# Opening a sequence's tiles without products with zero states, and clamping the exponentials on GpSimd after the exponential

## The chip, the cores and the metric

The kernel runs on one core of a Trainium2 chip. The metric is the device time of one execution in microseconds (us), as a median of three runs. The engines are named as in the profile: PE is TensorE, with PEld its weight loads, DVE is VectorE, ACT is ScalarE, POOL is GpSimd and SP is SyncE, which here only issues DMAs.

## The reference, cut to what matters

Two layers run over two sequences of 1024 tokens of width 256. Layer 0 adds a gated scan and a feed-forward block that keeps the 102 largest of 1024 values in each row. Layer 1 adds a lookup-table feed-forward block and the attention that the change touches. That attention has 16 heads, 64 slots per head, and is causal:

```python
s = jnp.clip(hs @ Ws1.T @ Ws2.T + bs2, -32.0, 32.0)   # per head: T x 64
z = jax.lax.cumlogsumexp(s, axis=2); es = jnp.exp(s); enz = jnp.exp(-z)
A = where(mask, einsum('bhtd,bhjd->bhtj', q, k) * scale, 0)
ok = enz * einsum('bhtj,bhjm->bhtm', A, es)
qv = softmax(ok)
W2 = where(mask, einsum('bhtm,bhjm->bhtj', qv * enz, es), 0)
o = einsum('bhtj,bhjd->bhtd', W2, v)
```

Because it is causal, it can be computed tile by tile with three running sums per head: the sum of `es` (it gives `enz`), the sum of k times `es` (it gives `ok` of what lies before the tile), and the sum of `es` times v (it gives `o` of what lies before the tile). All three are zero where a sequence begins.

## The kernel before

The 2048 tokens are 16 tiles of 128 rows (`TILES`), 8 to a sequence (`SEQ_TILES`), so tiles 0 and 8 open a sequence. A long setup (scan, tables of weights, first half of layer 0 for tile 0) comes ahead of the tiles. Then every engine runs its own function `step(i, g)` for tile `i` and group `g`. A group is four heads, so a tile has four steps. `tiles` writes tile 0, 14 and 15 out and runs tiles 1 to 13 in one loop. The order of work on each engine is the order in which its `step` is written; there is no scheduler. Engines meet by semaphores: `unit(eng, sem, i, g)` waits until `sem` has been counted up for that tile and group.

A step is a software pipeline: in step (i, g) the scores of group g are computed (`now`), the projections and exponentials of the next group are made (`nxt`), the values of group g-1 (`prv`) and the output of group g-2 (`prv2`) are finished. Layer 0 of later tiles is spread over the same steps: on DVE the search for the 102 largest (`l0_top`: MAX8, line 1157, and MATCH_REPLACE8, line 1154, on 128x1024), on PE its products in steps g=0, 1 and 3. The lookup feed-forward adds PE work to steps g=0 and g=3.

These places are touched or spoken of:

- PE begins a step with eight transposes of the rotated q and k (line 668), which wait for POOL's rotation. Then, in bank 3, it multiplies `es` by the triangle `tri` and adds the carried sum `csum` through `last_row` (lines 676 and 677), transposes the probabilities of the group before (line 687), which wait for `g_pr` of POOL, and transposes `es` (line 692). Then come `A = q k` (line 708), the product of the transposed probabilities with `s_v` (line 734), the scores with `s_qk` (line 744), the new sums, and the projections. All products stand under line 514, the helper `mm`.
- ACT takes banks into SBUF (line 867), makes the softmax exponentials (1096), copies `o_sb`, then the values `v_sb` (1108), the exponentials `es` (1110), and the tanh of the gate (1115).
- DVE masks A (1485), takes the reciprocal of the sums (1490), masks W2 (1504), multiplies for the rotation (1447, 1448), adds to `s_qk` (1534) and `s_v` (1555), clamps the scores out of PSUM into `es` (1560), and takes the reciprocal of the softmax sums (1563). `renew` zeroes the states at tiles 0 and 8 (1427) and tests for that tile in the loop.
- POOL finishes the rotation (1720, 1721), then makes the probabilities (1730, 1733) and counts up `g_pr`, then multiplies by the gate (1742). In step g=1 it waits for DVE's `z_hid` (line 1165) before 1730.

Of the kernel before, what the change touches and what calls it, by code (L numbers as in the profile page):

```python
# [24 lines left out]
P = 128  # L25
# [18 lines left out]
CLAMP = 32.0  # L44
QK_SCALE = float(DK) ** -0.5
# [52 lines left out]
def build(nc, a, out):  # L98
    with ExitStack() as ctx:
# [121 lines left out]
        s_scale, s_bias, clip_hi, clip_lo, exp_scale = (scales[:, 23 + n:24 + n] for n in range(5))  # L221
# [109 lines left out]
        reset_qk = sem("reset_qk")  # L331
# [13 lines left out]
        v_sc = sem("v_sc")  # L345
# [45 lines left out]
        def tiles(eng, step):  # L391

            for g in range(GROUPS):
                step(0, g)
            with eng.Fori(1, TILES - 2) as i:
# [114 lines left out]
        def _(pe):  # L512
# [148 lines left out]
            def step(i, g):  # L661
                now, nxt, prv, prv2, tile1, tile2 = parts(i, g)
                n1, p1, p2 = (g + 1) % GROUPS, (g - 1) % GROUPS, (g - 2) % GROUPS
                if now:
# [52 lines left out]
                if prv:  # L717
# [5 lines left out]
                    for h in range(GH):  # L723
                        lo, q = (h % 2) * M, h // 2
                        mm(bank[:, 6 - h % 2, q * P:(q + 1) * P], esT[lo:lo + M, p1 % 2, q * P:(q + 1) * P], pT[lo:lo + M, q * P:(q + 1) * P], True, True)

                    unit(pe, v_s2, i, g - 1 - GROUPS)
                    if g == 1:
                        reached(pe, reset_v, i, 1, 1)
# [7 lines left out]
                def scores():  # L737
# [3 lines left out]
                    for h in range(GH):  # L741
                        s = (GH * g + h) * M
                        mm(bank[:, 4, h * M:(h + 1) * M], am[:, h * P:(h + 1) * P], es[:, g % 2, h * M:(h + 1) * M], True, False)
                        ins = mm(bank[:, 4, h * M:(h + 1) * M], qkT[:, h * P:(h + 1) * P], s_qk[:, s:s + M], False, True)
# [39 lines left out]
                if prv:  # L784

                    unit(pe, v_w2, i, g - 1)
                    for h in range(GH):
                        q, w = h // 2, slot(h) * P
                        ins = mm(bank[:, 6 + h % 2, 256 + q * P:256 + (q + 1) * P], wm[:, w:w + P], v_sb[:, p1 % 2, h * P:(h + 1) * P], False, q == 1)
# [45 lines left out]
                if g == 1:  # L835
# [9 lines left out]
                    if tile1:  # L845
                        unit(pe, v_sc, i, g + 1)
                        l0_out(i + 1)
# [17 lines left out]
        def _(act):  # L865
# [163 lines left out]
            act.wait_ge(v_scale, 18)  # L1029
# [10 lines left out]
            def step(i, g):  # L1040
# [85 lines left out]
        def _(dve):  # L1126
# [236 lines left out]
            for n in range(N_TOP - 1):  # L1363
# [6 lines left out]
                if n == LUT + 2:  # L1370
# [28 lines left out]
                    tt(clip_hi, s_scale, w_scales[:, 3:4], ALU.mult).then_inc(v_scale, 1)  # L1399
                    dve.wait_ge(v_scale, 16)  # L1400
                    ts(clip_lo, clip_hi, -CLAMP, None, ALU.mult).then_inc(v_scale, 1)
                    dve.wait_ge(v_scale, 17)
                    ts(clip_hi, clip_hi, CLAMP, None, ALU.mult).then_inc(v_scale, 1)
# [18 lines left out]

            def renew(i, states, done):

                def zero():
                    for x in states:
                        dve.memset(x, 0.0).then_inc(done, 1)
                if isinstance(i, int):
                    if i % SEQ_TILES == 0:
                        zero()  # L1430
                    else:
                        dve.sem_inc(done, len(states))
# [381 lines left out]
```

## Time and profile before

| | before |
|---|---|
| median of three runs | 1411.83 us (1410.36 to 1414.12) |
| the profiled execution | 1412.81 us |
| its span, first to last instruction | 1411.0 us |
| granted TensorE clock, mean of the span | 0.987 |
| PE busy | 1320.6 us, 94% |
| DVE busy | 1242.5 us, 88% |
| ACT busy | 651.7 us, 46% |
| POOL busy | 721.9 us, 51% |

The span and the profiled execution's time differ by 1.8 us, which lies outside the first and last instruction. Busy shares are means over stages with different limits: the setup takes the first 179 us, then the 16 tiles follow one another until about 1390 us, and a short tail ends at 1411 us. In the trace a step begins where PE's eight transposes of line 668 begin.

### The profile page before, as it was taken

What the parts mean: (1) busy time and instruction counts of PE and PEld (TensorE: products, weight loads), DVE (VectorE), ACT (ScalarE), POOL (GpSimd) and SP (SyncE); (2) the same over time, 40 slices, a digit from 0 to 9 for tenths busy, and PEclk for the clock granted to TensorE, in tenths of its full rate; (3) what the DMA queues carried; (4) which work ended last, traced back from release to release, by engine and by line L of the source; (5) the groups of instructions that cost most, each with busy time, mean ns of one, the idle gap of its engine ahead of it and who ended that gap; (6) DMA issues with size and microseconds to landing.
All of it is one profiled execution on the core that took longest, in us unless ns stands there. A gap on an engine that the chain in (4) does not pass through costs nothing.

```text
span 1411.0 us, 30385 instructions
## 1 busy us (share of the span) xinstructions
PE 1320.6 (94%) x10380; PEld 981.0 (70%) x10380; DVE 1242.5 (88%) x1907; ACT 651.7 (46%) x1916; POOL 721.9 (51%) x840
## 2 busy tenths in 40 slices
PE   4777579999999999999999999999999999999996
PEld 2332257777787877777777778787777777777875
DVE  7898998989898999999898989899999989897552
ACT  4356534444444444444444444454444444444453
POOL 4003645464545546555556454564655555645464
PEclk9899899999999999999999999999999999999998
DMA  9260000000000000000000000000000000000000
GB/s 304 93 213 1 8 1 9 2 13 1 5 6 4 7 4 7 4 7 0 11 0 11 0 4 7 4 7 4 7 1 10 0 11 0 7 1 5 2 5 4
DMA packets 20915, 27.87 MB, mean 20 GB/s; under 512 B 2854, under 2 KB 18906, under 8 KB 19852
## 3 DMA queue, kind: packets, MB, share of 16 engines
q1 hardware_dynamic: 20876, 27.36, 5.7%
q8 instruction: 23, 0.38, 0.1%
q14 instruction: 16, 0.13, 0.0%
HBM read 23.16 MB, written 4.19 MB: 19 GB/s over the span
## 4 chain that ended last, share of the span: by engine, by line
DVE 47%; PE 27%; issue 20%; ACT 3%; DVEq 2%; POOL 1%; DMA 1%; POOLq 0%; SPq 0%; ACTq 0%
PE bank L514 23%; DVE zbuf L1154 10%; DVE top L1157 9%; DVE arena L1448 4%; DVE arena L1490 3%; DVE arena L1504 2%; DVE arena L1447 1%; DVE arena L1560 1%; PE bank L668 1%; ACT arena L1096 1%; DVE arena L1537 1%; DVE arena L1485 1%; DVEq L80 1%; DVE s_qk L1534 1%; PE bank L537 1%
## 5 line engine op out<-in xcount | busy, mean ns | idle before, releaser
L867 ACT ACTIVATE arena<-bank 128x512 f32<-128x512 f32 (+3 forms) x400 | 230.5, 610 | 400.9 <-PE bank L781 323.2
L514 PE MATMUL bank<-arena 128*128 128x128 f32 (+3 forms) x3072 | 391.0, 283 | 3.0 <-DVE arena L1485 1.1
L514 PE MATMUL bank<-w_f,x_f 128*128 128x512 f16 x1536 | 357.8, 381 | 7.5 <-POOL w_f L1657 2.4
L514 PEld LDWEIGHTS bank<-arena 128*128 128x128 f32 (+2 forms) x3072 | 327.7, 181 | 35.4 <-ACT arena L867 5.5
L514 PEld LDWEIGHTS bank<-w_f,x_f 128*128 128x128 f16 x1536 | 147.1, 99 | 170.1 <-ACT arena L867 10.8
L1157 DVE MAX8 top<-zbuf 128x8 f32<-128x1024 f32 x208 | 254.0, 1221 | 9.6 <-DVE zbuf L1154 2.3
L1154 DVE MATCH_REPLACE8 zbuf<-top,zbuf 128x1024 f32<-128x1024 f32 x192 | 232.2, 1209 | 0.2
L1720 POOL TENSOR_TENSOR arena<-arena 128x512 f32<-128x512 f32 x64 | 81.8, 1277 | 255.9 <-DVE arena L1448 254.4
L1490 DVE RECIPROCAL arena<-csum 128x256 f32<-128x256 f32 x64 | 111.4, 1740 | 0.0
L1096 ACT ACTIVATE arena<-arena,small 128x64 f32<-128x64 f32 x256 | 85.5, 337 | 47.2 <-DVE small L1539 47.2
L514 PE MATMUL bank<-s_qk,arena 128*128 128x64 f32 x512 | 99.0, 275 | 0.0
L514 PE MATMUL bank<-wo,arena 128*128 128x256 f16 x768 | 96.2, 276 | 1.1 <-ACT arena L867 1.1
L1702 POOL TENSOR_SCALAR small<-small 128x4 f32<-128x4 f32 x64 | 12.4, 194 | 163.0 <-ACT arena L1068 161.6
L1730 POOL TENSOR_TENSOR arena<-arena 128x256 f32<-128x256 f32 x64 | 46.8, 731 | 90.6 <-DVE zbuf L1165 48.2
L1447 DVE TENSOR_TENSOR arena<-bank,rope_now 128x1024 f32<-128x1024 f32 x64 | 77.4, 1210 | 14.3 <-PE bank L514 12.5
L514 PEld LDWEIGHTS bank<-wo,arena 128*128 128x128 f16 x768 | 70.4, 98 | 20.0 <-issue 10.8
L1721 POOL TENSOR_TENSOR arena<-arena 128x512 f32<-128x512 f32 x64 | 81.5, 1274 | 0.0
L514 PEld LDWEIGHTS bank<-s_qk,arena 128*128 128x128 f32 x512 | 77.7, 192 | 0.0
L1448 DVE TENSOR_TENSOR arena<-bank,rope_now 128x1024 f32<-128x1024 f32 x64 | 77.7, 1214 | 0.0
L1714 POOL TENSOR_TENSOR og_part<-arena,og_part 128x512 f16<-128x512 f32 x64 | 74.2, 1159 | 5.1
L1068 ACT ACTIVATE arena<-arena 128x128 f32<-128x128 f32 x256 | 75.9, 315 | 0.0
L514 PE MATMUL bank<-x_f,w_lut 128*128 128x128 f16 (+1 forms) x1152 | 73.1, 219 | 0.0
(244 smaller groups left out, 2378.2 us busy)
## 6 DMA issues: line engine op xcount, KB each, us to landing
wo<-in_u SPq DMA_DIRECT2D x4, 512.0 KB, 5.9
x_in<-in_u SPq DMA_DIRECT2D x16, 128.0 KB, 2.0
w_f<-in_wqT SPq DMA_DIRECT2D x2, 1024.0 KB, 6.0
w_f<-in_wvT SPq DMA_DIRECT2D x2, 1024.0 KB, 10.0
arena<-in_wkT SPq DMA_DIRECT2D x2, 1024.0 KB, 4.8
xy_scratch<-wo SPq DMA_DIRECT2D x4, 512.0 KB, 10.7
wo<-in_woT SPq DMA_DIRECT2D x1, 2048.0 KB, 8.2
xy_in<-xy_scratch SPq DMA_DIRECT2D x16, 128.0 KB, 2.0
```

The lines of the kernel that those rows point to most:

```text
L514: return pe.matmul(o, lhsT, rhs, start=start, stop=stop)
L867: return act.activation(o, i_, ACT.Copy, scale=scale)
L1068: act.activation(t1[:, w * P:(w + 1) * P], o_sb[:, w * P:(w + 1) * P], ACT.Square, accum_out=small[:, 4, w:w + 1]).then_inc(c_o, 1)
L1096: act.activation(x, x, ACT.Exp, bias=small[:, 0, h:h + 1], scale=-1.0, accum_out=small[:, 1, h:h + 1]).then_inc(c_soft, 1)
L1154: dve.match_replace(out=zw, in_to_replace=top8[:, r % 2, :], in_values=src, imm_value=LOW).then_inc(z_top, 1)
L1157: dve.max(out=top8[:, r % 2, :], in_=src).then_inc(z_top, 1)
L1447: tt(t1.rearrange("p (h a m) -> p h a m", a=2, m=64), v, cos, ALU.mult).then_inc(v_rope, 1)
L1448: tt(t2.rearrange("p (h a m) -> p h a m", a=2, m=64), v[:, :, ::-1, :], sin, ALU.mult).then_inc(v_rope, 1)
L1490: dve.reciprocal(enz, csum[:, g * 256:(g + 1) * 256]).then_inc(v_enz, 1)
L1714: tt(og_part[:, 1, :], o_gated, og_part[:, 0, :], ALU.subtract).then_inc(g_og, 1)
L1720: tt(half(qk, 0), half(t1, 0), half(t2, 0), ALU.subtract).then_inc(g_rope, 1)
L1721: tt(half(qk, 1), half(t1, 1), half(t2, 1), ALU.add).then_inc(g_rope, 1)
```

## The change

Four things are done.

1. At tiles 0 and 8 the products with states that are zero are left out on PE: the product with `csum` (4 a tile), those with `s_qk` (16 a tile) and those with `s_v` (12 a tile, in steps g=1 to 3; in step g=0 the group is still one of the tile before). DVE writes the new states there by a copy and not by an addition. The zeroing of `s_qk` and `csum` is gone; of `s_v` only the last group's quarter is zeroed (128x256), in steps (0, 1) and (8, 1).
2. Since tile 8 must differ, `tiles` writes it out: tile 0, a loop over tiles 1 to 7, tile 8, a loop over 9 to 13, tiles 14 and 15. The test in the loop is gone.
3. The clamp moves behind the exponential. ACT takes the exponential straight from PSUM, and POOL clamps the result between exp(-32) and exp(32) in SBUF, between the rotation and the probabilities. DVE's clamp out of PSUM is gone. PE now waits for POOL (`g_es`) and not for ACT (`c_es`) before the product with `tri`.
4. On ACT the exponential stands ahead of the copy of `v_sb`, where it stood behind it.

```diff
             for first in range(0, TILES, SEQ_TILES):
                 for g in range(GROUPS):
-                    step(i, g)
+                    step(first, g)
+                with eng.Fori(first + 1, min(first + SEQ_TILES, TILES - 2)) as i:
+                    for g in range(GROUPS):
+                        step(i, g)
...
+        def opens(i):
+            return isinstance(i, int) and i < TILES and i % SEQ_TILES == 0
...  (PE)
+                state = not (opens(i) and g > 0)
-                    unit(pe, c_es, i, g)
-                    if g == 0:
-                        reached(pe, reset_qk, i, 2, 2)
+                    unit(pe, g_es, i, g)
-                    mm(bank[:, 3, 0:256], tri[:], es[:, g % 2, :], True, False)
-                    mm(bank[:, 3, 0:256], last_row[:], csum[:, g * 256:(g + 1) * 256], False, True).then_inc(p_cs, 1)
+                    ins = mm(bank[:, 3, 0:256], tri[:], es[:, g % 2, :], True, opens(i))
+                    if not opens(i):
+                        ins = mm(bank[:, 3, 0:256], last_row[:], csum[:, g * 256:(g + 1) * 256], False, True)
+                    ins.then_inc(p_cs, 1)
...
-                    for h in range(GH):
+                    for h in range(GH if state else 0):
                         lo, q = (h % 2) * M, h // 2
                         ins = mm(bank[:, 6 + h % 2, 256 + q * P:256 + (q + 1) * P], pT[lo:lo + M, q * P:(q + 1) * P], s_v[lo:lo + M, 2 * p1 + q, :], q == 0, False)
...
-                        ins = mm(bank[:, 4, h * M:(h + 1) * M], qkT[:, h * P:(h + 1) * P], s_qk[:, s:s + M], False, True)
+                        if not opens(i):
+                            ins = mm(bank[:, 4, h * M:(h + 1) * M], qkT[:, h * P:(h + 1) * P], s_qk[:, s:s + M], False, True)
...  (ACT)
+                    unit(act, p_s, i, g + 1)
+                    unit(act, p_s2, i, g - 1)
+                    act.activation(es[:, (g + 1) % 2, :], bank[:, 3, 0:256], ACT.Exp, scale=exp_scale).then_inc(c_es, 1)
                     unit(act, p_v, i, g + 1)
                     unit(act, p_s2, i, g - 1)
                     act.activation(v_sb[:, (g + 1) % 2, :], bank[:, 4, :], ACT.Copy, scale=unscale).then_inc(c_v, 1)
-                    unit(act, v_sc, i, g + 1)
-                    act.activation(es[:, (g + 1) % 2, :], es[:, (g + 1) % 2, :], ACT.Exp, scale=exp_scale).then_inc(c_es, 1)
...  (DVE)
-                    reached(dve, p_ok, i, GROUPS, GROUPS)
-                    reached(dve, c_cs, i, GROUPS, GROUPS)
-                    renew(i + 1, [s_qk[:], csum[:]], reset_qk)
...
-                if nxt:
-                    unit(dve, p_s, i, g + 1)
-                    unit(dve, c_es, i, g)
-                    unit(dve, p_s2, i, g - 1)
-                    ts(es[:, (g + 1) % 2, :], bank[:, 3, 0:256], clip_lo, clip_hi, ALU.max, ALU.min).then_inc(v_sc, 1)
...
-                if g == 0 and now:
-                    reached(dve, v_s2, i, GROUPS, 0)
-                    renew(i, [s_v[:]], reset_v)
...  (POOL)
+                if nxt:
+                    unit(pool, c_es, i, g + 1)
+                    apart(pool)
+                    x = es[:, (g + 1) % 2, :]
+                    ts(x, x, ES_MIN, ES_MAX, ALU.max, ALU.min).then_inc(g_es, 1)
```

How the instructions stand before and after, at three places. Line numbers of the changed kernel differ from those of before.

POOL in step (0, 2), before (rotation, a normalization of layer 0, probabilities, gate):

```order
L1720 TENSOR_TENSOR arena<-arena 128x8x64
L1721 TENSOR_TENSOR arena<-arena 128x8x64
L1626 TENSOR_TENSOR norm<-norm,rows 128x256
L1628 TENSOR_TENSOR norm<-norm,rows 128x256
L1633 TENSOR_TENSOR x<-norm,xy_in 128x256
L1730 TENSOR_TENSOR arena<-arena 128x256
L1733 TENSOR_TENSOR arena<-arena,small 128x256
```

The same place of the changed kernel:

```order
L1702 TENSOR_TENSOR arena<-arena 128x8x64
L1703 TENSOR_TENSOR arena<-arena 128x8x64
L1608 TENSOR_TENSOR norm<-norm,rows 128x256
L1610 TENSOR_TENSOR norm<-norm,rows 128x256
L1615 TENSOR_TENSOR x<-norm,xy_in 128x256
L1710 TENSOR_SCALAR arena<-arena 128x256
L1717 TENSOR_TENSOR arena<-arena 128x256
L1720 TENSOR_TENSOR arena<-arena,small 128x256
```

The clamp (line 1710 there) has come between the normalization and the probabilities.

ACT at the end of the loop's step g=3, before (output taken into SBUF, values, exponential, tanh):

```order
L867 ACTIVATE arena<-bank 128x512
L80 REGISTER_ALU
L1108 ACTIVATE arena<-bank,scales 128x512
L1110 ACTIVATE arena<-arena,scales 128x256
L1115 ACTIVATE arena<-bank,scales 128x512
```

The same place of the changed kernel:

```order
L874 ACTIVATE arena<-bank 128x512
L81 REGISTER_ALU
L1115 ACTIVATE arena<-bank,scales 128x256
L1118 ACTIVATE arena<-bank,scales 128x512
L1123 ACTIVATE arena<-bank,scales 128x512
```

The exponential stands ahead of the values now and reads a bank, where it read SBUF.

PE in step g=1 up to the scores (tile 8 stood in the loop before; triangle, carried sum, transposes, A and the product with the transposed probabilities, `s_v`, projections, scores), before:

```order
L514 MATMUL bank<-arena,tri 128x256
L514 MATMUL bank<-csum,last_row 128x256
L80 ISA
L687 MATMUL bank<-ident,arena 128x128 x2
L692 MATMUL bank<-ident,arena 128x128 x2
L514 MATMUL bank<-arena 128x128 x8
L80 REGISTER_ALU
L514 MATMUL bank<-s_v,arena 128x128 x4
L514 MATMUL bank<-w_f,x_f 128x512 x12
L80 REGISTER_ALU
L514 MATMUL bank<-arena 128x64
L514 MATMUL bank<-s_qk,arena 128x64
```

The same place in tile 8 of the changed kernel:

```order
L519 MATMUL bank<-arena,tri 128x256
L693 MATMUL bank<-ident,arena 128x128 x2
L698 MATMUL bank<-ident,arena 128x128 x2
L519 MATMUL bank<-arena 128x128 x8
L519 MATMUL bank<-w_f,x_f 128x512 x12
L519 MATMUL bank<-arena 128x64 x8
```

The products with `csum`, `s_v` and `s_qk` are gone; the eight of 128x64 that are left are the four scores within the tile and the four new sums.

## Rows read from the trace of the kernel before

**Rows 1.** Busy time by engine in one tile: stretch, its us, PE, PEld, DVE, ACT, POOL.

```profile
865.98:942.13 76.15, 75.90 (x626) 58.38 (x624) 71.18 (x109) 34.92 (x113) 41.78 (x50) 1.00 0.02 5
```

**Rows 2.** Timeline, PE's first instruction of a step: start, us, engine, line, operation.

```profile
178.95 1.09 PE L668 MATMUL bank<-ident,arena 128*128 128x128 f32 x8 [1.68 <-POOL arena L1721]
...
218.86 1.04 PE L668 MATMUL bank<-ident,arena 128*128 128x128 f32 x8
...
253.63 1.04 PE L668 MATMUL bank<-ident,arena 128*128 128x128 f32 x8
...
767.73 1.04 PE L668 MATMUL bank<-ident,arena 128*128 128x128 f32 x8
...
865.98 1.04 PE L668 MATMUL bank<-ident,arena 128*128 128x128 f32 x8
...
886.59 1.04 PE L668 MATMUL bank<-ident,arena 128*128 128x128 f32 x8
...
907.40 1.04 PE L668 MATMUL bank<-ident,arena 128*128 128x128 f32 x8
...
923.11 1.04 PE L668 MATMUL bank<-ident,arena 128*128 128x128 f32 x8
...
942.13 1.04 PE L668 MATMUL bank<-ident,arena 128*128 128x128 f32 x8
...
1342.77 1.04 PE L668 MATMUL bank<-ident,arena 128*128 128x128 f32 x8
...
1358.48 1.04 PE L668 MATMUL bank<-ident,arena 128*128 128x128 f32 x8
```

**Rows 3.** Timeline of PE in a loop's step g=1, 962.75 to 983.54 us.

```profile
964.05 0.59 PE L514 MATMUL bank<-csum,last_row 128*128 128x256 f32 x2
964.49 0.38 PE L687 MATMUL bank<-ident,arena 128*128 128x128 f32 x2
964.71 0.38 PE L692 MATMUL bank<-ident,arena 128*128 128x128 f32 x2
965.21 1.80 PE L514 MATMUL bank<-arena 128*128 128x128 f32 x16
966.85 0.61 PE L514 MATMUL bank<-s_v,arena 64*128 64x128 f32 x8
967.39 2.76 PE L514 MATMUL bank<-w_f,x_f 128*128 128x512 f16 x12
...
970.16 0.39 PE L514 MATMUL bank<-s_qk,arena 128*128 128x64 f32 x2
970.38 0.39 PE L514 MATMUL bank<-arena 128*128 128x64 f32 x2
...
976.12 3.02 PE L514 MATMUL bank<-w_f,x_f 128*128 128x512 f16 x12
```

**Rows 4.** DVE's zeroing: count, ns min/median/max, first and last start.

```profile
L1427 DVE MEMSET s_qk<- x2: 912/912/912, 168.6 to 779.8; 128x1024 f32 x2
```

**Rows 5.** DVE's clamp in one tile: count, busy us, mean ns.

```profile
L1560 DVE TENSOR_SCALAR arena<-bank,scales 128x256 f32<-128x256 f32 x4 | 2.2, 539 | 0.0
```

**Rows 6.** Timeline of DVE, two successive masks of A.

```profile
949.51 0.69 DVE L1485 TENSOR_TENSOR arena<-bank,tri 128x512 f32<-128x512 f32 x1
...
968.23 0.67 DVE L1485 TENSOR_TENSOR arena<-bank,tri 128x512 f32<-128x512 f32 x1
```

**Rows 7.** POOL in one tile: busy us, mean ns, idle before and its releasers.

```profile
L1730 POOL TENSOR_TENSOR arena<-arena 128x256 f32<-128x256 f32 x4 | 2.9, 731 | 5.7 <-DVE zbuf L1165 3.2 <-DVE small L1563 2.5
...
L1668 POOL COPY rope_now<-rope_tab 128x128 f32 x1 | 0.4, 362 | 0.0
```

**Rows 8.** Waits in the same tile: total us, times, longest.

```profile
PEld bank L687 <- POOL arena L1733: 0.3, 1, 0.3
```

**Rows 9.** Two operations of unequal length: ns min/median/max.

```profile
L1165 DVE SCALAR_TENSOR_TENSOR zbuf<-zbuf,thr x16: 1283/1284/2002, 136.1 to 1282.2; 128x1024 f32<-128x1024 f32 x16
L1657 POOL TENSOR_TENSOR w_f<-w_f x12: 1153/1338/3200, 127.2 to 163.3; 128x512 f16<-128x512 f32 x12
```

More of the change, by code:

```diff
@@ L220, in build @@
         wo_scale, sum_down, sum_up = (scales[:, 20 + n:21 + n] for n in range(3))
-        s_scale, s_bias, clip_hi, clip_lo, exp_scale = (scales[:, 23 + n:24 + n] for n in range(5))
+        s_scale, s_bias, exp_scale = (scales[:, 23 + n:24 + n] for n in range(3))
         ws2_raw = s_v[:, :, :].rearrange("p h n -> p (h n)")
@@ L344, in build @@
         p_s = sem("p_s")
-        v_sc = sem("v_sc")
+        g_es = sem("g_es")
         c_es = sem("c_es")
@@ L391, in tiles @@
         def tiles(eng, step):
-            for g in range(GROUPS):
-                step(0, g)
-            with eng.Fori(1, TILES - 2) as i:
+            for first in range(0, TILES, SEQ_TILES):
                 for g in range(GROUPS):
-                    step(i, g)
+                    step(first, g)
+                with eng.Fori(first + 1, min(first + SEQ_TILES, TILES - 2)) as i:
+                    for g in range(GROUPS):
+                        step(i, g)
             for i in (TILES - 2, TILES - 1):
@@ L724, in step @@
                         lo, q = (h % 2) * M, h // 2
-                        mm(bank[:, 6 - h % 2, q * P:(q + 1) * P], esT[lo:lo + M, p1 % 2, q * P:(q + 1) * P], pT[lo:lo + M, q * P:(q + 1) * P], True, True)
+                        ins = mm(bank[:, 6 - h % 2, q * P:(q + 1) * P], esT[lo:lo + M, p1 % 2, q * P:(q + 1) * P], pT[lo:lo + M, q * P:(q + 1) * P], True, True)
                     unit(pe, v_s2, i, g - 1 - GROUPS)
-                    if g == 1:
-                        reached(pe, reset_v, i, 1, 1)
+                    if opens(i) and g == GROUPS - 1:
+                        pe.wait_ge(reset_v, 1 + i // SEQ_TILES)
                     if now:
                         unit(pe, v_sg, i, g)
-                    for h in range(GH):
+                    for h in range(GH if state else 0):
                         lo, q = (h % 2) * M, h // 2
@@ L788, in step @@
                         q, w = h // 2, slot(h) * P
-                        ins = mm(bank[:, 6 + h % 2, 256 + q * P:256 + (q + 1) * P], wm[:, w:w + P], v_sb[:, p1 % 2, h * P:(h + 1) * P], False, q == 1)
+                        ins = mm(bank[:, 6 + h % 2, 256 + q * P:256 + (q + 1) * P], wm[:, w:w + P], v_sb[:, p1 % 2, h * P:(h + 1) * P], not state and q == 0, q == 1)
                     ins.then_inc(p_o, 1)
@@ L1421, in _ @@
             l0_top(1, range(6, TOP_FIRST))
[L1423 to L1432, printed above, removed]
-                else:
-                    apart(dve)
-                    with dve.If(i == SEQ_TILES):
-                        zero()
-                    with dve.Else():
-                        dve.sem_inc(done, len(states))
             def rope(i, g):
@@ L1470, in step @@
                     j, top = 1, list(range(TOP_FIRST, TOP_OF[3][1]))
-                if g == -1:
-                    dve.wait_ge(t_hot, 3 * LUT)
-                    renew(0, [s_qk[:], csum[:]], reset_qk)
                 if g == 2 and tile2:
@@ L1533, in step @@
                     s = s_qk[:, g * 256:(g + 1) * 256]
-                    tt(s, s, bank[:, 4, 256:512], ALU.add).then_inc(v_su, 1)
+                    if opens(i):
+                        dve.tensor_copy(s, bank[:, 4, 256:512]).then_inc(v_su, 1)
+                    else:
+                        tt(s, s, bank[:, 4, 256:512], ALU.add).then_inc(v_su, 1)
                     unit(dve, v_enz, i, g)
@@ L1554, in step @@
                     s = s_v[:, 2 * p1:2 * p1 + 2, :]
-                    tt(s, s, bank[:, 5, 0:256].rearrange("p (q n) -> p q n", q=2), ALU.add).then_inc(v_s2, 1)
-                if nxt:
-                    unit(dve, p_s, i, g + 1)
-                    unit(dve, c_es, i, g)
-                    unit(dve, p_s2, i, g - 1)
-                    ts(es[:, (g + 1) % 2, :], bank[:, 3, 0:256], clip_lo, clip_hi, ALU.max, ALU.min).then_inc(v_sc, 1)
+                    new = bank[:, 5, 0:256].rearrange("p (q n) -> p q n", q=2)
+                    if opens(i) and g > 0:
+                        dve.tensor_copy(s, new).then_inc(v_s2, 1)
+                    else:
+                        tt(s, s, new, ALU.add).then_inc(v_s2, 1)
+                    if opens(i) and g == 1:
+                        apart(dve)
+                        dve.memset(s_v[:, 2 * GROUPS - 2:2 * GROUPS, :], 0.0).then_inc(reset_v, 1)
                 if now:
```

13 lines of the change are left out of this document (4 added, 9 removed).

## The prediction

> **What bounds the kernel now.** Three views answer this, read in this order. The busy times of one tile come first [rows 1]: of 76.15 us PE is busy 75.90 and DVE 71.18, so both look full, and POOL (41.78) and ACT (34.92) do not. Busy time alone can't say which of the two sets the pace, so the second view is the timeline, cut at PE's first instruction of each step [rows 2]. In the tile from 865.98 the four steps last 20.61, 20.81, 15.71 and 19.02 us. The step from 1342.77 to 1358.48, in the last tile, lasts 15.71 as well, although layer 0 has no search for the largest values left there, which is most of DVE's work. A step that keeps its length to a hundredth when DVE's work goes is set by PE. The third view is PE's own rows inside a step [rows 3], where the little that PE still waits is to be seen: the gap before A (964.71 to 965.21, 0.50 us, against 0.22 for the two like transposes from 964.49) is 0.28 too long, and the twelve projection products at 976.12 take 3.02 against 2.76 at 967.39, 0.26 more. A third wait, 0.3 us a tile, is that of the transposed probabilities for POOL [rows 8].
>
> The exception is where a sequence opens. From 767.73 to 865.98 are 98.25 us [rows 2]: one step g=3 (19.02) and tile 8, which therefore takes 79.23, 3.08 more than its neighbours. DVE's three zeroings, each of 0.91 us like that of `s_qk` [rows 4], lie just there. Tile 0, from 178.95 to 253.63, takes 74.68, 39.91 of it in its first two steps.
>
> **The change part by part.**
>
> *Products left out on PE.* Starts give the pace, since durations overlap [rows 3]: the product with `csum` takes 964.49 - 964.05 = 0.44, one with `s_qk` 970.38 - 970.16 = 0.22, the four with `s_v` 967.39 - 966.85 = 0.54. A step of an opening tile saves 0.44 + 4 x 0.22 = 1.32, and 0.54 more in three steps: 6.9 us a tile. If PE alone set the pace, tile 8 would take 76.15 - 6.9 = 69.3, less the waits below.
>
> *DVE in an opening tile.* It would then be the next limit. It loses the zeroings and four clamps of 0.539 [rows 5]: 71.18 - 2.16 = 69.0 busy. It also has 76.15 - 71.18 = 4.97 of gaps in a tile [rows 1]; if all vanish its tile is 69.0, if none does 74.0. I take the middle, 71.5, since two masks of A stand 18.72 us apart [rows 6] where PE's own step is 20.61, so that stretch is DVE's own length already. Tile 8 then goes from 79.23 to 71.5: **-7.7**. Low and high end: 68.5 (PE alone) and 74.0, so -10.7 to -5.2.
>
> *Tile 0.* In its first two steps PE waits for DVE already (39.91, where PE's own lengths would allow less), and DVE loses three clamps (one ahead of the tile) and one zeroing there: 3 x 0.54 + 0.91 = 2.5. In its last two (253.63 - 218.86 = 34.77, like 15.71 + 19.02) PE would save 3.7 and DVE again steps in; I take two thirds as in tile 8, 2.5. Together **-5.0**, ends -2.5 (the first part alone) and -6.9 (all of PE's). The zeroings of 168.6 us lie behind projections that PE still makes until the first rotation, and those cover them: nothing.
>
> *The clamp leaves DVE in the other tiles.* PE sets their pace, so 2.16 us less on DVE are hidden under PE's products. What counts are PE's three waits. The gap before A comes from ACT, which has the tanh, two copies for layer 0 and then q and k to take into SBUF; its exponential waited for DVE's clamp and now comes ahead of the values, in time in which ACT idled, so the tanh and all behind it move up: 0.28 saved. The 0.26 in the projections hangs on the copy of the output, and that on softmax exponentials which DVE's row releases; DVE now comes 0.54 or more earlier: 0.26 saved. Together 0.54; the ends are nothing and, with the wait for POOL, 0.8.
>
> *The clamp arrives on POOL.* No row of before shows a clamp there. From below it is bounded by the copy of 128x128, 0.36 us; from above by the two-input operation of the same 128x256, 0.731 [rows 7]; I take 0.6, nearer to the row of equal size. It stands ahead of the probabilities, which count up `g_pr`, and behind it are queued those, the gate product and the next output scaling. The cover is POOL's idle time just there: 5.7 us a tile, 3.2 in step g=1 and 2.5 over the other three, so 0.83 each [rows 7]. A clamp of 0.6 fits, because the reciprocal that the probabilities wait for loses DVE's clamp ahead of it. Some 0.15 of the wait of 0.3 [rows 8] even goes. Without that cover, each 0.1 us over 0.83 costs 0.3 us a tile. So an inner tile saves 0.7 us, and twelve of them (1 to 7 and 9 to 13) **-8.4**; tile 14, half without layer 0, **-0.3**. Ends for the twelve: 0 and -10.
>
> The Trainium skill (GPSIMD Engine Reference, Performance versus the Vector engine) measures an elementwise addition at 1.96 times VectorE's time on GpSimd. An estimate from that page, twice 0.539, makes the clamp 1.06 us, and the rival of the dear clamp below gives what follows for the sum; no run here shows a clamp on POOL yet.
>
> *Tile 8 written out, two loops.* Written-out and looped tiles have equal steps (15.71 in tile 15 and in the loop [rows 2]): nothing.
>
> Sum: -7.7 - 5.0 - 8.4 - 0.3 = -21.4. Against the profiled execution (1412.81, of which 1411.0 is span) that is 1391.4; it lies 1.0 above the median of the runs, 1411.83, so for the median **1390.4**.
>
> **The rivals.**
>
> *Only the opening tiles gain* (0.23). PE's small waits are replaced by others of the same size, say the exponential taking ACT's time where the output copy waits. For it: the steps repeat to 0.02 us and may be held by more than one chain. Against it: both gaps end on ACT, which is freed. 1390.4 + 8.7 = 1399.
>
> *PE alone sets the opening tiles too* (0.09). For it: DVE is behind only for a tile and may lag, then catch up where layer 0 leaves PE's steps long. Against: PE needs DVE's masks in every step. Tile 8 at 68.5 and tile 0 at -6.9: 1390.4 - 3.0 - 1.9 = 1385.5.
>
> *A dear clamp* (0.10). If it takes 1.1 us, midway between the 0.731 of rows 7 and twice that, it overruns the cover by 0.27 in three steps of each of 16 tiles, 13 us; a part is given back where PE is not the limit (opening tiles), say 11: 1401. The factor of the Trainium skill's GPSIMD Engine Reference leads to this time.
>
> *Slower* (0.06). The clamp is a POOL operation that nothing keeps from meeting DVE's two-input operation of line 1165, since it stands ahead of the wait for `z_hid`. Rows 9 show such operations taking 1.283 to 2.002 us on DVE, and 1.153 to 3.200 on POOL [rows 9]. If every clamp were stretched to 1.46 (twice 0.731, two passes), the overrun of 0.63 in three steps of 16 tiles is 30 us and the whole comes to 1390.4 + 30 = 1420. It decides from 0.83 + 21.4/48 = 1.28 us a clamp. Against it: when the clamp is ready in step g=1, line 1165 should be at its end, and the other steps have no such operation.
>
> The Trainium skill (SBUF — State Buffer, Who interferes with whom) has a VectorE instruction with two SBUF inputs and a GpSimd instruction that reads SBUF exclude each other for their whole length; the long ones among rows 9 agree with it.
>
> *Nothing measurable* (0.06). DVE's copies, the new waits and the change between two loops give back what is saved: 1408 to 1412.
>
> **How the numbers follow.** My forecast has 0.46 and by itself 1386 to 1395. With the rivals, 1384 to 1403 leaves out some 0.15. A measurement of this kernel tells about 0.3% (4 us) from no change. Faster by more: 0.46 + 0.23 + 0.09 + 0.10 = 0.88; within: 0.06; slower: 0.06.
>
> **What would show it.** In the new profile steps of inner tiles should be near 20.6, 20.3, 15.7 and 18.9; if they stay at 20.61, 20.81, 15.71, 19.02 the first rival holds. Tile 8 should take 71.5 with PE waiting for DVE or for ACT behind it; at 69 the second. The clamp's own row on POOL should be 0.36 to 0.73 us; idle time of PE ahead of the transposed probabilities that ends on POOL in every step means the third or fourth. The gap before A should be 0.22. What would make me wrong most is a chain that I don't see, held by PE's steady steps until now, such as `g_es` late for the product with `tri`.

## The result: 0.5% faster, a third of the forecast

| | before | after |
|---|---|---|
| median | 1413.09 us (1410.36 to 1414.69, 5 runs) | 1405.28 us (1403.55 to 1407.44, 5 runs) |
| ratio, 95% interval | | 0.9947 (0.9934 to 0.996) |
| profiled execution, its span | 1412.81, 1411.0 us | 1407.44, 1405.7 us |
| mean granted clock | 0.987 | 0.984 |

The gain is 7.8 us between the medians, where 21.4 were forecast. (Before is given here by five runs, ahead of the prediction by three of them, so its median moved from 1411.83 to 1413.09.) The profiled execution of after happens to be the longest of its five, so between the two traces only 5.3 us are to be seen.

The timeline of after, cut again at PE's first instruction of a step (line 674 now), shows tile 8 and then an inner tile of the second sequence.

```profile
784.85 1.04 PE L674 MATMUL bank<-ident,arena 128*128 128x128 f32 x8
805.15 1.04 PE L674 MATMUL bank<-ident,arena 128*128 128x128 f32 x8
825.58 1.04 PE L674 MATMUL bank<-ident,arena 128*128 128x128 f32 x8
840.58 1.04 PE L674 MATMUL bank<-ident,arena 128*128 128x128 f32 x8
859.35 0.87 PE L674 MATMUL bank<-ident,arena 128*128 128x128 f32 x6
...
936.40 1.04 PE L674 MATMUL bank<-ident,arena 128*128 128x128 f32 x8
957.29 1.04 PE L674 MATMUL bank<-ident,arena 128*128 128x128 f32 x8
977.42 1.04 PE L674 MATMUL bank<-ident,arena 128*128 128x128 f32 x8
993.13 1.04 PE L674 MATMUL bank<-ident,arena 128*128 128x128 f32 x8
1012.60 0.60 PE L674 MATMUL bank<-ident,arena 128*128 128x128 f32 x4
```

The inner tile's steps are 20.89, 20.13, 15.71 and 19.47 us (19.37 in the first sequence), against 20.61, 20.81, 15.71 and 19.02 in [rows 2]. Step g=1 won 0.68; g=0 lost 0.28 and g=3 lost 0.35 to 0.45. An inner tile therefore takes 76.11 us in the first sequence, where it took 76.15. Cutting both traces at the same places gives the account of the whole, beside the kernel of the first experiment, which leaves the clamp out:

| stretch | forecast | after | without clamp |
|---|---|---|---|
| ahead of tile 0 | 0 | -1.0 | -1.6 |
| tile 0 | -5.0 | -1.2 | -2.6 |
| step g=3 of tile 7 and tile 8 | -7.7 | -4.4 | -6.3 |
| other inner steps (tiles 1 to 7, 9 to 13) | -8.4 | +0.9 | -10.0 |
| tile 14 | -0.3 | -0.4 | -0.7 |
| tile 15 and tail | 0 | +0.7 | -0.4 |
| span | -21.4 | -5.3 | -21.6 |

(Tile 8 of before took 77.82 us by itself, 788.16 to 865.98; 1.41 of the surplus that [rows 2] show stood in the step ahead of it. The row above holds both. Of its -4.4 in after, tile 9 gives 0.9 back in "other inner steps": it takes 77.05 us, the four tiles behind it 76.16 to 76.20.)

The clamp's own rows come first. Its line over the whole program (count, ns min/median/max), and what POOL waited for ahead of it (us, times):

```profile
L1710 POOL TENSOR_SCALAR arena<-arena x64: 1059/1076/1552, 178.0 to 1366.5; 128x256 f32<-128x256 f32 x64
...
  ACT arena L1115: 36.5, 17
```

It takes 1.08 us where 0.6 was forecast and 0.731 was the upper bound. In the inner tile, POOL's groups that answer to [rows 7], and the waits of PE:

```profile
L1710 POOL TENSOR_SCALAR arena<-arena 128x256 f32<-128x256 f32 x5 | 5.8, 1159 | 2.5 <-ACT arena L1115 2.2
L1717 POOL TENSOR_TENSOR arena<-arena 128x256 f32<-128x256 f32 x4 | 2.9, 730 | 0.0
```

```profile
PEld bank L693 <- POOL arena L1720: 0.7, 1, 0.7
...
PEld bank L519 <- POOL arena L1710: 0.3, 1, 0.3
PE bank L693 <- POOL arena L1720: 0.3, 1, 0.3
```

POOL's idle time of 5.7 us ahead of the probabilities is now 0.0. Of it, 2.5 us stand ahead of the clamp, nearly all in step g=1; in the other steps the clamp has used all that there was, and more. The timeline at the head of a step g=3 shows how this reaches PE.

```profile
916.72 1.04 PE L674 MATMUL bank<-ident,arena 128*128 128x128 f32 x8
916.93 1.09 POOL L1710 TENSOR_SCALAR arena<-arena 128x256 f32<-128x256 f32 x1
...
917.99 0.73 POOL L1717 TENSOR_TENSOR arena<-arena 128x256 f32<-128x256 f32 x1
918.07 0.30 PEld L519 LDWEIGHTS bank<-arena,tri 128*128 128x128 f32 x2 [0.55 <-POOL arena L1710]
918.07 0.70 PE L519 MATMUL bank<-arena,tri 128*128 128x256 f32 x2 [0.31 <-POOL arena L1710]
...
918.79 0.61 POOL L1720 TENSOR_TENSOR arena<-arena,small 128x256 f32<-128x256 f32 x1
...
919.46 0.44 PE L693 MATMUL bank<-ident,arena 128*128 128x128 f32 x2 [0.26 <-POOL arena L1720]
```

PE waits twice: for the clamp before the product with `tri`, and for the probabilities behind it before their transposes. (The 0.55 and 0.31 are one wait, seen by the weight load and by the product.) Where the same pair stands in step g=1, PE starts the transposes 1.74 us after the step, like the 1.74 of [rows 3], and the gap before A has shrunk from 0.50 to 0.29:

```profile
959.03 0.38 PE L693 MATMUL bank<-ident,arena 128*128 128x128 f32 x2
959.25 0.38 PE L698 MATMUL bank<-ident,arena 128*128 128x128 f32 x2
959.54 1.80 PE L519 MATMUL bank<-arena 128*128 128x128 f32 x16
...
970.46 2.78 PE L519 MATMUL bank<-w_f,x_f 128*128 128x512 f16 x12
973.07 1.04 PE L542 MATMUL bank<-ident,zbuf 128*128 128x128 f32 x8
```

The projections last 2.78 (3.02 in [rows 3]), and the transposes of `zbuf` start 2.61 us behind them. In the trace of before these stood 3.05 behind (start at 979.17):

```profile
979.17 1.06 PE L537 MATMUL bank<-ident,zbuf 128*128 128x128 f32 x8
```

0.21 and 0.44 us make 0.65 of the 0.68 that step g=1 gained. Tile 8 and the inner tile in busy times (PE, PEld, DVE, ACT, POOL; the second stretch ends 0.09 us ahead of the tile's end at 1012.60):

```profile
784.85:859.35 74.50, 70.51 (x562) 51.83 (x560) 69.92 (x103) 34.94 (x113) 45.85 (x54) 1.00 0.02 7
...
936.40:1012.51 76.11, 75.67 (x625) 58.32 (x624) 70.53 (x104) 35.02 (x113) 46.32 (x55) 1.00 0.02 5
```

PE's busy time did fall with the products, from 75.67 in the inner tile to 70.51 in tile 8, by 5.2 us (by the starts of the products 6.9 were forecast), but PE now idles 4.0 us there.

### The profile page after: what moved, and what is told of

Read it like the earlier page. It is cut to its first block, busy times and chain, and to the rows that moved or that the text cites. A ratio compares the mean times of both kernels' runs of the same rounds, so it can differ in the third digit from the quotient of the medians.

```text
span 1405.7 us, 29969 instructions
## 1 busy us (share of the span) xinstructions
PE 1312.7 (93%) x10252; PEld 970.2 (69%) x10252; DVE 1224.5 (87%) x1836; ACT 653.1 (46%) x1916; POOL 793.5 (56%) x904
## 4 chain that ended last, share of the span: by engine, by line
PE 69%; DVE 15%; issue 8%; POOL 5%; ACT 1%; DMA 0%; POOLq 0%; DVEq 0%; SPq 0%; ACTq 0%
PE bank L519 61%; PE bank L674 3%; DVE zbuf L1162 3%; DVE top L1165 2%; DVE arena L1434 2%; PE bank L788 1%; PE bank L693 1%; DVE arena L1280 1%; PE bank L542 1%; POOL arena L1717 1%; DVE norm L1194 1%; PE bank L698 1%; POOL norm L1608 1%; POOL norm L1610 1%; POOL arena L1720 1%
## 5 line engine op out<-in xcount | busy, mean ns | idle before, releaser
L519 PE MATMUL bank<-arena 128*128 128x128 f32 (+3 forms) x3072 | 386.1, 284 | 2.4 <-DVE arena L1468 1.7
L1710 POOL TENSOR_SCALAR arena<-arena 128x256 f32<-128x256 f32 x64 | 75.3, 1176 | 39.1 <-ACT arena L1115 36.5
L1684 POOL TENSOR_SCALAR small<-small 128x4 f32<-128x4 f32 x64 | 12.4, 194 | 144.7 <-ACT arena L1075 143.5
L519 PE MATMUL bank<-s_qk,arena 128*128 128x64 f32 x448 | 86.6, 275 | 0.0
L674 PE MATMUL bank<-ident,arena 128*128 128x128 f32 x512 | 66.6, 273 | 3.8 <-POOL arena L1703 3.8
```

The lines of the kernel that those rows point to most:

```text
L519: return pe.matmul(o, lhsT, rhs, start=start, stop=stop)
L674: ins = pe.transpose(bank[:, h // GH, (h % GH) * P:(h % GH + 1) * P], qk[:, h * P:(h + 1) * P], ident[:])
```

## The experiments

Medians are of the runs beside runs of the kernel before on the same chip; the ratio is to those. An inner tile is given by its four steps. The diffs are cut to the lines that tell the run apart. They are against the changed kernel, but that of the clamp part alone is against the kernel before, and that of the late clamp against the run ahead of it. "Without a clamp" means that the edit of the first experiment is in the run too. Runs without a clamp leave out the bounds on the exponentials.

**The clamp left out.**

```diff
-                    unit(pe, g_es, i, g)
+                    unit(pe, c_es, i, g)
...  (POOL)
-                if nxt:
-                    unit(pool, c_es, i, g + 1)
-                    apart(pool)
-                    x = es[:, (g + 1) % 2, :]
-                    ts(x, x, ES_MIN, ES_MAX, ALU.max, ALU.min).then_inc(g_es, 1)
```

> The changed kernel with the clamp left out altogether (no bounds on the exponentials; everything else as changed; TensorE waits for ScalarE's exponential again). Theory P, the probabilities on GpSimd are late by the clamp of 1.18 us: steps of inner tiles fall from 20.89, 20.13, 15.72, 19.37 to about 20.6, 20.1, 15.7, 18.8 (75.3 a tile), the opening tiles lose 2 us more each, in all 1388 to 1393. Rival Q, the steps g=0 and g=3 were lengthened by the exponential ahead of the values on ScalarE or by the two loops: the steps stay, 1402 to 1406.

1392.91 us, ratio 0.9863 (0.9847 to 0.988); 20.60, 20.12, 15.72, 18.76 = 75.20. That is 12.4 us less than the changed kernel (11.9 by the two ratios): the price of POOL's clamp. PE is busy in all of an inner tile now (75.20 of 75.20), and tile 8 takes 73.21:

```profile
776.11:849.32 73.21, 70.05 (x561) 51.79 (x560) 69.00 (x103) 34.74 (x113) 41.42 (x50) 1.00 0.03 7
950.00:1025.20 75.20, 75.20 (x630) 58.56 (x628) 69.95 (x104) 35.02 (x115) 41.72 (x50) 1.00 0.02 5
```

POOL's idle time ahead of the probabilities, from its timeline over one tile:

```profile
1020.75 0.73 POOL L1712 TENSOR_TENSOR arena<-arena 128x256 f32<-128x256 f32 x1 [0.39 <-DVE small L1548]
...
1037.04 0.73 POOL L1712 TENSOR_TENSOR arena<-arena 128x256 f32<-128x256 f32 x1 [2.94 <-DVE zbuf L1173]
...
1057.13 0.73 POOL L1712 TENSOR_TENSOR arena<-arena 128x256 f32<-128x256 f32 x1 [0.34 <-DVE small L1548]
```

With DVE's clamp gone, DVE's reciprocal comes earlier and this wait is 0.34 to 0.41 us in three steps, not the 0.83 of [rows 7]. With a shorter clamp back at that place on DVE (0.285 us, the next experiment) it is 0.54 to 0.61. So half of the cover that the forecast counted was made by the clamp that the change removes.

**The clamp on DVE, in SBUF behind the exponential**, at the place of the old one.

```diff
+                if nxt:                                   (DVE, behind s_v)
+                    unit(dve, c_es, i, g + 1)
+                    apart(dve)
+                    x = es[:, (g + 1) % 2, :]
+                    ts(x, x, ES_MIN, ES_MAX, ALU.max, ALU.min).then_inc(g_es, 1)
```

> The changed kernel with the same clamp behind the exponential, but on VectorE, in SBUF, at the place in its order where the clamp out of PSUM stood. Theory P: inner tiles of 75.3 to 75.6, opening tiles a little behind the kernel without a clamp, 1390 to 1396; the clamp takes 0.3 to 0.54 us there. If VectorE's load was what held the steps (rival R), inner tiles are back at 76.15 and the whole is 1400 or more.

1411.07 us, ratio 0.9992 (0.9982 to 1.0002); 20.60, **21.39**, 15.72, 18.76. The expectation missed. Against the run without a clamp step g=1 lost 1.27 us; two waits of that tile say why:

```profile
DVE arena L1550 <- ACT arena L1115: 1.0, 1, 1.0
PE bank L542 <- DVE zbuf L1173: 0.9, 1, 0.9
```

The clamp is cheap there (median 0.285 us), but DVE waits 1.0 us for ACT's exponential in g=1, the masked hidden values (line 1173) queue behind it, and PE's transposes of them wait 0.9.

**The clamp on DVE, in step g=1 behind the hidden values.**

```diff
-                if nxt:
+                if nxt and g != 1:
...
                 if g == 1 and tile1:
                     some(len(top))
                     l0_hidden(i + 1)
+                if nxt and g == 1:        (the same five lines)
```

> The clamp is on DVE in SBUF, as in the kernel that moved it there, but in step g=1 it stands behind the search's last operation that writes the hidden values and not ahead of it. The theory that the wait for ACT's exponential (1.0 us in g=1) delayed what the search hands to PE expects g=1 back near 20.12 us, inner tiles near 75.2 to 75.4 and 1392 to 1396 in all. A rival says that DVE has no room for a clamp and the wait anywhere in that step: then g=1 stays near 21.4 and the whole near 1411.

1396.0 us, ratio 0.9889 (0.9872 to 0.9905); 20.60, 20.33, 15.71, 18.76. The wait was the cause; with 75.40 a tile only 0.2 stays of the clamp.

**The zero-state part alone**: the clamp, its wait and ACT's order as before.

```diff
-                    unit(pe, g_es, i, g)
+                    unit(pe, c_es, i, g)
...  (DVE)
+                    ts(es[:, (g + 1) % 2, :], bank[:, 3, 0:256], clip_lo, clip_hi, ALU.max, ALU.min).then_inc(v_sc, 1)
```

> Only the zero-state part of the change (products left out, copies, two loops), with the clamp on VectorE out of PSUM ahead of the exponential as before. Theory P: inner tiles 76.15 as before, tile 8 from 79.2 to about 73, tile 0 3 us shorter, in all 1402 to 1404, so this part alone has all of the gain. If GpSimd did not matter, the opening tiles would be no shorter than in the changed kernel (74.5 and 73.5).

1406.38 us, ratio 0.9955 (0.9939 to 0.9972); 20.63, 20.79, 15.72, 19.02. From 765.85 (step g=3 of tile 7) to 859.79 are 93.94 us, 4.3 less than before, of which the tile behind gives 0.7 back. Before, that stretch held 3.1 us more than a like one of inner steps, where the three zeroings lie; so with DVE's clamp in place the products left out are worth only the other 1.2, less the 0.7.

**The clamp part alone**, the states as before; PE's wait and ACT's order are as in the changed kernel.

```diff
-                    ts(es[:, (g + 1) % 2, :], bank[:, 3, 0:256], clip_lo, clip_hi, ALU.max, ALU.min).then_inc(v_sc, 1)
...  (POOL)
+                    ts(x, x, ES_MIN, ES_MAX, ALU.max, ALU.min).then_inc(g_es, 1)
```

> Only the clamp part of the change, on the kernel before (zeroing by VectorE, all products, one loop). Theory P: inner tiles 76.1, nothing gained or lost, 1409 to 1414. If the clamp part were a loss hidden by the zero-state part, 1416 or more; if it held the gain, 1405.

1412.36 us, ratio 0.9999 (0.9989 to 1.0009); 20.89, 20.12, 15.71, 19.37. So the whole gain of the change is the zero-state part, and the clamp part is worth nothing, a win of 0.67 and losses of 0.28 and 0.35 in each inner tile.

**Which products bound an opening tile.** Without a clamp, the products with the states are made in tile 8 (with the sums of the sequence before, so the second sequence gets other values) and still left out in tile 0:

```diff
-                state = not (opens(i) and g > 0)
+                state = not (opens(i) and i == 0 and g > 0)
```

> No clamp at all, and in tile 8 the products with csum, s_qk and s_v are made (they read the states of the sequence before, so the results of the second sequence are other ones); DVE still writes the states by a copy, and tile 0 leaves its products out. Theory that DVE sets the pace where a sequence opens: PE has the 6.9 us of these products to spare, tile 8 and the two steps behind it grow by 0 to 2 us over the 114.90 us that the kernel without the clamp needs for them (776.11 to the third step of tile 9), total near 1393 to 1395. Rival, PE sets it: they grow by 5 to 7 us and the total is near 1399.

1394.33 us, ratio 0.9876 (0.9857 to 0.9895). Tile 8 and the two steps behind it take 115.91 us, 1.01 more than without the products (114.90). Tile 8 is an inner tile then: its steps are 20.60, 20.10, 15.73 and 18.76. Leaving the products out takes 5.1 us of PE's busy time (75.19 to 70.05; 6.9 by the starts), and 1.0 is all that it is worth. It also shows that the surplus of 3.1 us which tile 8 had before was not a matter of the products: it is gone with them made. What the run has in place of before's are the copies, the missing zeroings and tile 8 written out; these three were not separated. Where it went in step g=3 is to be seen on PE, first with the products kept, then without:

```profile
833.93 0.60 PE L519 MATMUL bank<-arena,tri 128*128 128x256 f32 x2
834.36 0.59 PE L519 MATMUL bank<-csum,last_row 128*128 128x256 f32 x2
834.79 0.38 PE L694 MATMUL bank<-ident,arena 128*128 128x128 f32 x2
```

```profile
832.17 0.60 PE L519 MATMUL bank<-arena,tri 128*128 128x256 f32 x2
833.14 0.44 PE L693 MATMUL bank<-ident,arena 128*128 128x128 f32 x2 [0.38 <-POOL arena L1715]
```

The 0.43 of the product with `csum` has become a wait of 0.38 for POOL's probabilities: 0.86 us from `tri` to the transposes with it, 0.97 without.

**DVE made lighter.** Without a clamp and without six of the search operations of each tile, so that layer 0 keeps other values:

```diff
+SKIP = (4, 5, 12, 13, 18, 19)
...
-                    if strike:
+                    if n in SKIP:
+                        dve.sem_inc(z_top, 1)
+                    elif strike:
```

> No clamp, and six of DVE's search operations of each tile are left out (some 7 us of DVE's work; the feed-forward block of layer 0 keeps other values). If DVE limits only the tiles that open a sequence, tile 8 falls from 73.21 to 68 to 70 us while inner tiles stay at 75.2. If another chain holds the opening tiles, tile 8 stays at 73. The setup gets shorter too, so the total does not tell.

1383.82 us in one run, but the setup gets shorter too, so only the tiles count. Tile 8 takes 71.66 us, inner tiles 75.17; with the two steps behind it, 112.64 where a like stretch of inner steps makes 115.87. So 3.2 us show now, where 1.0 did: the lighter DVE was worth 2.2 of them. Busy times of tile 8, and a PE row with a wait that is left:

```profile
770.15:841.81 71.66, 69.73 (x562) 52.02 (x560) 62.42 (x94) 34.88 (x113) 41.40 (x50) 1.00 0.02 7
```

```profile
817.68 0.62 PE L789 MATMUL bank<-ident_b,og_part 128*128 128x128 f16 x8 [0.43 <-POOL og_part L1699]
```

DVE is busy 62.42 of 71.66 and no longer the limit, yet the 68 to 70 us of the expectation were not reached. PE waits for POOL's normalized output (0.42 and 0.43), for ACT ahead of A (0.26 and 0.24) and for POOL's probabilities (0.38). The same waits, of the same sizes, stand in tile 8 of the run without a clamp. What the lighter DVE took away there is a wait of 0.33 for DVE and this one of 0.91 for ACT:

```profile
810.66 1.47 PE L519 MATMUL bank<-w_f,x_f 128*128 128x512 f16 x6 [0.91 <-ACT arena L874]
```

Neither theory had a chain through ACT and POOL beside DVE's.

**One operation in POOL's clamp**, the minimum alone.

```diff
-                    ts(x, x, ES_MIN, ES_MAX, ALU.max, ALU.min).then_inc(g_es, 1)
+                    ts(x, x, ES_MAX, None, ALU.min).then_inc(g_es, 1)
```

> The clamp on POOL keeps only its upper bound (one operation, the minimum, where it has two; the lower bound is left out). If POOL pays for each of the two operations, the instruction falls from 1.18 us to about 0.7 and, the cover being 0.83 us a step, nearly all of the loss goes: 1393 to 1395. If POOL pays for reading and writing the tile, it stays at 1.1 to 1.2 us and the time at 1405.

```profile
L1710 POOL TENSOR_SCALAR arena<-arena x64: 843/858/1334, 178.1 to 1359.6; 128x256 f32<-128x256 f32 x64
```

1400.89 us, ratio 0.9926 (0.9907 to 0.9945), between the two expectations: the second operation costs 0.218 us of 1.076, and the first with the pass 0.858. Inner tiles take 75.68 in the first sequence, in the steps 20.68, 20.12, 15.71 and 19.16. From 0.858 to 1.076 us of clamp a tile grows by 0.42, 1.9 us for each us: two of four steps pay. Taken one by one, step g=0 has lost 0.08 against no clamp at 0.858 and 0.29 at 1.076, step g=3 0.40 and 0.61, so each grows about as the clamp does. An estimate from these: a clamp starts to cost at 0.858 - 0.08 = 0.78 in g=0 and at 0.858 - 0.40 = 0.46 in g=3, not at 0.83 in each.

**ACT's order turned back**, without a clamp: the values ahead of the exponential.

```diff
+                    act.activation(v_sb[:, (g + 1) % 2, :], bank[:, 4, :], ACT.Copy, scale=unscale).then_inc(c_v, 1)
                     act.activation(es[:, (g + 1) % 2, :], bank[:, 3, 0:256], ACT.Exp, scale=exp_scale).then_inc(c_es, 1)
-                    act.activation(v_sb[:, (g + 1) % 2, :], bank[:, 4, :], ACT.Copy, scale=unscale).then_inc(c_v, 1)
```

> No clamp, and on ACT the values stand ahead of the exponential again, as in the kernel before. Theory that ACT's new order gives the gain of step g=1 (20.79 to 20.12): g=1 goes back to 20.7 to 20.8 and g=3 to 19.0, total near 1405. Rival, the gain is that DVE has lost its clamp: the steps stay at 20.60, 20.12, 15.72, 18.76 and the total at 1393.

1391.62 us in one run; 20.60, 20.12, 15.71, 18.77. The steps are those of the first experiment to 0.01 us: ACT's order gives nothing, and the gain of g=1 comes with the loss of DVE's clamp. That loss does two things at once. DVE has 0.54 us less to do, and ACT's exponential no longer waits for the clamp, which it did in an inner tile of before (us in total, times, longest):

```profile
ACT arena L1110 <- DVE arena L1560: 1.6, 3, 0.8
```

No run separates the two.

**ACT's new order with DVE's clamp out of PSUM**, zero-state part as changed.

```diff
+                    unit(act, v_sc, i, g + 1)
+                    act.activation(es[:, (g + 1) % 2, :], es[:, (g + 1) % 2, :], ACT.Exp, scale=exp_scale).then_inc(c_es, 1)
                     unit(act, p_v, i, g + 1)
```

> The zero-state part with the clamp on DVE out of PSUM as before, and on ACT the exponential ahead of the values. Theory of ACT's order: g=1 falls to 20.1 to 20.3 and g=3 to 18.8, about 1396 in all. Rival, DVE's clamp: the steps stay at 20.63, 20.79, 15.72, 19.02 and the total at 1406.

1413.98 us in one run; 20.63, 20.89, 15.71, 19.59. Worse than either expectation. ACT's wait for that clamp in one tile:

```profile
ACT arena L1114 <- DVE arena L1554: 7.3, 3, 2.7
```

The values and the tanh now queue behind a wait of 7.3 us a tile. The order is only possible once the exponential no longer waits for DVE.

**The clamp shared**: POOL in its steps g=0 and g=1, where the cover holds, DVE in g=2 and g=3.

```diff
+                if nxt and g >= 2:        (DVE, behind s_v: the five lines with dve)
...  (POOL)
-                if nxt:
+                if nxt and g < 2:
```

> The changed kernel, but the clamp is shared: POOL makes it in its steps g=0 and g=1 (for the exponentials that PE reads in steps g=1 and g=2, which kept their 20.12 and 15.72 us with POOL's clamp), DVE in SBUF in steps g=2 and g=3 (for PE's steps g=3 and g=0, which POOL's clamp made 0.6 and 0.3 us longer). If a clamp costs only where nothing covers it, inner tiles fall to 75.2 us and the whole to 1392 to 1395, as without a clamp. Rival: the total work on POOL or DVE counts, whichever step it stands in; then it lies between the kernel with DVE's late clamp (1396.0) and the changed kernel (1405), near 1400.

1394.19 us, ratio 0.9866 (0.985 to 0.9883); 20.60, 20.14, 15.72, 18.78 = 75.24, within 0.04 us a tile of no clamp at all. It leaves nothing of the reference out and beats both kernels, the changed one by some 11 us (1394.19 against 1405.28). A clamp costs what its step does not cover, not what it takes: here POOL's in its step g=1 takes 1.51 us, and the step of PE behind it stays at 15.72.

```profile
947.46 1.09 POOL L1715 TENSOR_SCALAR arena<-arena 128x256 f32<-128x256 f32 x1
963.25 1.51 POOL L1715 TENSOR_SCALAR arena<-arena 128x256 f32<-128x256 f32 x1 [2.22 <-ACT arena L1115]
```

## Why the prediction was wrong, by its own steps

The step that failed is the one that puts the clamp on POOL into idle time at no price: "I take 0.6" for its length and "0.83 each" for the cover. Measured are 1.076 us and a cover that ends at some 0.46 to 0.78, and the price was 12.4 us. Of the 16.1 us between the forecast and the traces, the inner tiles hold 9.3, tile 0 3.8 and tile 8 3.3.

- *The clamp on POOL*, "I take 0.6". It is 1.076 us (median). The upper bound of 0.731 was a two-input operation of the same size and did not bound a one-input operation with two arithmetic steps. The rival of the dear clamp had its size (1.1) and its loss of 13 us, measured 12.4; the median lies 4 us above its 1401, and it was the case that came. That its loss agrees is luck in part: it had 0.27 in each of three steps, and measured are 0.29 in g=0, 0.61 in g=3 and nothing elsewhere. The Trainium skill (GPSIMD Engine Reference, Performance versus the Vector engine) has a factor of 1.96 over VectorE for an addition; on 0.539 this gave an estimate of 1.06, near the measured 1.076. The nearness is luck too, since the 0.539 were read out of PSUM: in SBUF, where POOL has its clamp, VectorE does it in 0.285, and then the factor is 3.8.
- *The cover*, "0.83 each". The idle time was a wait for DVE's reciprocal, and the change itself moves that reciprocal ahead. The run without a clamp shows 0.34 to 0.41 left, and two clamp sizes put the point at which it starts to cost near 0.78 in g=0 and 0.46 in g=3, so PE had some slack beyond POOL's idle time. The forecast used the earlier reciprocal as a reason for fitting, when it took cover away. It charged three steps; two paid, g=0 and g=3. Its last warning, `g_es` late for the product with `tri`, came true as well: PE waits 0.31 us for it at the head of g=3.
- *Inner tiles*, -8.4 with "0.54 together" from the gaps: the size was right without the clamp's price (0.95 a tile without a clamp, of which 0.67 in step g=1 is there in after as well; 0.26 in g=3 is lost to the clamp). The cause was not: ACT's new order, given 0.28 of it, gives nothing (values first, same steps). Shown is that the gain comes with the loss of DVE's clamp. Whether by DVE's shorter row or by ACT's exponential, which no longer waits 1.6 us a tile for it, stays open. The first rival, that inner tiles gain nothing, had their sum (76.11 against 76.15) but not its reason: the steps did not stay, and what took the gain back was POOL's clamp, not the exponential.
- *Tile 8*, -7.7 with DVE as the next limit: the kind of limit was right in part, the size not. It is -4.4 in after and -6.3 without the clamp. DVE is busy 69.00 us there without the clamp, as the forecast had it, but of its 4.97 us of gaps, half of which the middle let vanish, 4.2 stayed (73.21 less 69.00). The 6.3 are 3.1 for the surplus over inner steps, 1.2 that inner steps gain as well, and 2.0 for the products, 1.0 of which the next two steps give back; keeping the products costs the same 1.0. The forecast's middle gave the products 4.6 (7.7 less 3.1). DVE was too full for them (a lighter DVE was worth 2.2 more), and beside DVE stood a chain through ACT and POOL, which the forecast didn't have. The rival that PE alone sets the opening tiles, with tile 8 at 68.5, is refuted by the same runs.
- *Tile 0*, -5.0: -1.2, and -2.6 without the clamp, at the forecast's own low end. Ahead of it, 1.0 came that wasn't forecast; the setup varies by more than that between the kernels here (175.1 to 179.0 us to the first step), and its cause stays open. The first step of tile 0 grew by 1.39, the second shrank by 1.50. The forecast has no term for the clock, and the granted clock was not the same. The first step of tile 0, before and then after (stretch, its us, busy times of PE, PEld, DVE, ACT and POOL, granted clock):

```profile
178.95:196.44 17.49, 13.86 (x109) 10.14 (x109) 16.87 (x25) 8.67 (x22) 5.80 (x5) 1.00 0.00 1
```

```profile
177.93:196.81 18.88, 14.65 (x99) 9.34 (x100) 16.82 (x25) 9.93 (x26) 7.00 (x7) 0.91 0.00 0
```

In after the clock stood at its lower level, 1.2 GHz, for a part of this step (the mean is 0.60 over the 4 us from 188.00; in the 4 us ahead of them PE was busy 2.66) and of the next (mean 0.92). With the zero-state part alone the first step kept 1.00 and took 17.59; with the clamp part alone it had 0.91 and took 18.63. How much of tile 0's miss is the clock wasn't separated.

- *Tile 14*, -0.3: -0.4. *Two loops at nothing*: the steps of g=2 are 15.71 in both loops; but g=3 is 19.37 in the first loop and 19.44 to 19.47 in the second. It is so where POOL's clamp stands in two loops (with one operation in it 19.16 and 19.24), and not with the zero-state part alone (19.02 in both) nor with POOL's clamp in one loop (19.37 on both sides); this small difference stays open.
- *Slower by contention*: POOL's clamp does meet DVE's masked hidden values in step g=1 and is stretched to 1.50 us, once a tile. The argument against that rival, that the other would be at its end by then, was wrong; what kept the rival from coming true is that only one clamp in four is stretched, and that one where POOL idles, 2.2 us of it still ahead of the clamp. In the other steps the clamp takes 1.06 to 1.09.

That the kernel without a clamp comes to -21.6, next to the forecast's -21.4, is chance: it leaves out the clamp that the forecast had priced, its inner tiles gain more and its opening tiles less than forecast.

## What to carry to other kernels

An idle time is cover only as long as what ends it stays where it is: before moving work into a gap, ask whether the same change moves the end of the gap, and take the gap step by step, not as a mean. An instruction of another kind is no upper bound for one that the trace lacks. Where the price is known only to a factor of two, see whether the gap holds the dearer one: here the forecast 0.6 us and the measured 1.076 lay on two sides of it. Work taken off the engine that looks full is worth what the next chain leaves, here 1.0 us of more than 5.

## What the runs showed of the hardware

- The clamp of 128x256 float32 in SBUF takes 1.076 us on POOL with two operations and 0.858 with one, both more than a multiplication of two inputs of the same tile (0.730). On DVE it is 0.539 out of PSUM [rows 5] and 0.285 in SBUF.
- POOL's clamp takes 1.50 us where it starts inside DVE's operation on two SBUF operands:

```profile
895.14 1.28 DVE L1173 SCALAR_TENSOR_TENSOR zbuf<-zbuf,thr 128x1024 f32<-128x1024 f32 x1
```

```profile
895.85 1.50 POOL L1710 TENSOR_SCALAR arena<-arena 128x256 f32<-128x256 f32 x1 [2.22 <-ACT arena L1115]
```

DVE's ends at 896.42; 1.07 us from there is 897.49, and POOL's ended at 897.35. It is as if it had waited for the other's end and then run at its usual length, less 0.14. The Trainium skill (SBUF — State Buffer, Who interferes with whom) has such a pair exclude each other for the whole instruction, whichever starts first holding the ports; the trace agrees, but for that 0.14.

- In reverse, DVE's clamp in SBUF, 0.28 to 0.29 us in 62 of 64 cases in the run with all clamps on DVE, takes 1.00 and 0.95 in the other two. Both start inside POOL's second operation of the rotation:

```profile
1318.26 1.26 POOL L1708 TENSOR_TENSOR arena<-arena 128x512 f32<-128x512 f32 x1
```

```profile
1318.67 1.00 DVE L1550 TENSOR_SCALAR arena<-arena 128x256 f32<-128x256 f32 x1 [1.39 <-ACT arena L1115]
```

POOL's ends at 1319.52; 0.285 us from there is 1319.81, and DVE's ended at 1319.67, again 0.14 less.
